# Stage D of a decoder kernel in another order: earlier first scores, scores two units ahead, projections behind attend

## The diff under test

In each pair's stage D the first scores (units 0 and 1) are issued after four projections and six of the eight v products, where they followed five projections and all of v. In the loop PE's order becomes turn(u), scores(u+2), attend(u), projection u+6, then accumulate and back; it was scores(u+1), accumulate, turn(u), projection u+5, back, attend(u). DVE normalises a unit ahead of its rope rather than behind it, and ACT copies the transposes ahead of the swap. Projections use banks 0 and 1 alone, so that each waits for the rope two before it; the first four had banks of their own. The sums of the exponentials get four places instead of two. One more head pair is turned back inside the loop (five, where it was four).

```diff
--- before.py
+++ after.py
@@ -277,7 +277,7 @@
         D_sw = sb("D_sw", [128, 2, TOK])
         D_qk = even([128, 2, 2, TOK])
         D_mx, D_nb = sb("D_mx", [128, 2, 2, 2]), sb("D_nb", [128, 2, 2, 2])
-        D_sum, D_rs = sb("D_sum", [128, 2, 2, 2]), sb("D_rs", [128, 2, 2, 2])
+        D_sum, D_rs = sb("D_sum", [128, 4, 2, 2]), sb("D_rs", [128, 2, 2, 2])
         D_p = even([128, 2, 2, KEYS])
         D_pT = even([128, 2, 2, KEYS])
         D_ao = even([128, HP, TILES, 128])
@@ -1008,12 +1008,12 @@
 
 
         UNITS = ROWS * HP
-        AHEAD = 5
-        FREE = UNITS - 4
+        AHEAD = 6
+        FREE = UNITS - 5
 
         def proj_bank(n):
 
-            return n if n < 4 else n % 2
+            return n % 2
 
         def back_bank(hp):
             return 2 if hp >= UNITS - FREE and hp % 2 else 0
@@ -1033,8 +1033,8 @@
             def project(hp, kind):
 
                 n = 2 * hp + kind
-                if n >= 4:
-                    pe.wait_ge(*D_t_ok(p, n - 1 if n >= 6 else n - 3))
+                if n >= 2:
+                    pe.wait_ge(*D_t_ok(p, n - 1))
                 pe.matmul(ps[:, proj_bank(n), :], D_w[:, kind, 128 * hp:128 * hp + 128], D_xT[:], start=True, stop=True)\
                   .then_inc(D_pr_ps.sem, 1)
 
@@ -1077,15 +1077,13 @@
                     mm = pe.matmul(o[:, 64:128], pT[2], v[1], start=False, stop=True)
                 mm.then_inc(D_o_ps.sem, 1)
 
-            for n in range(2 * TILES):
-                if n % 2 == 0:
-                    project(*divmod(n // 2, 2))
-
+            def values(n):
                 if n >= 2:
                     pe.wait_ge(*D_v_sb(p, n - 1))
                 t, half = divmod(n, 2)
                 pe.matmul(ps[:, 6 + half, :], D_xT[:, 128 * t:128 * t + 128], D_wv[:, 512 * half:512 * half + 512],
                           start=True, stop=True).then_inc(D_v_ps.sem, 1)
+
             def back(hp):
 
                 pe.wait_ge(*D_t_ok(p, 2 * HP))
@@ -1105,23 +1103,35 @@
                                    start=hp == 0 and t == 0, stop=hp == HP - 1 and t == TILES - 1)
                 mm.then_inc(D_wo_ps.sem, 1)
 
-            for n in range(TILES, AHEAD):
-                project(*divmod(n, 2))
-            pe.wait_ge(*D_t_ok(p, 4))
+            project(0, 0)
+            project(0, 1)
+            values(0)
+            values(1)
+            project(1, 0)
+            values(2)
+            values(3)
+            project(1, 1)
+            values(4)
+            values(5)
+            scores(0)
+            scores(1)
+            project(2, 0)
+            values(6)
+            values(7)
+            project(2, 1)
             pe.wait_ge(*D_v_sb(p, 2 * TILES))
-            scores(0)
             for u in range(UNITS):
-                if u + 1 < UNITS:
-                    scores(u + 1)
+                turn(u)
+                if u + 2 < UNITS:
+                    scores(u + 2)
+                attend(u)
+                if u + AHEAD < 2 * HP:
+                    project(*divmod(u + AHEAD, 2))
                 early = u - FREE
                 if early >= 1:
                     accumulate(early - 1)
-                turn(u)
-                if u + AHEAD < 2 * HP:
-                    project(*divmod(u + AHEAD, 2))
                 if early >= 0:
                     back(early)
-                attend(u)
             for hp in range(UNITS - FREE, HP):
                 back(hp)
                 accumulate(hp - 1)
@@ -1140,9 +1150,7 @@
                     ins = act.activation(D_sw[dst, kind, :], ps[src, proj_bank(n), :], ACT.Copy, scale=-1.0)
                 ins.then_inc(D_sw_ok.sem, 1)
 
-            for n in range(2 * TILES):
-                if n % 2 == 0:
-                    swap_halves(*divmod(n // 2, 2))
+            def values(n):
                 act.wait_ge(*D_v_ps(p, n + 1))
                 act.activation(D_v[:, n // 2, 512 * (n % 2):512 * (n % 2) + 512], ps[:, 6 + n % 2, :], ACT.Copy)\
                     .then_inc(D_v_sb.sem, 1)
@@ -1150,12 +1158,12 @@
             def exps(u):
                 act.wait_ge(*D_nb_ok(p, u + 1))
                 act.wait_ge(*D_pT_ps(p, max(u - 1, 0)))
-                act.wait_ge(*D_o_sb(p, max(u - 1, 0)))
+                act.wait_ge(*D_o_sb(p, max(u - 3, 0)))
                 for hh in range(2):
                     for t, keys in ((0, slice(0, 128)), (1, slice(128, KEYS))):
                         ins = act.activation(D_p[:, u % 2, hh, keys], ps[:, 2 + 2 * (u % 2) + hh, keys], ACT.Exp,
                                              bias=D_nb[:, u % 2, t, hh:hh + 1], scale=DH ** -0.5,
-                                             accum_out=D_sum[:, u % 2, t, hh:hh + 1])
+                                             accum_out=D_sum[:, u % 4, t, hh:hh + 1])
                 ins.then_inc(D_exp.sem, 1)
 
             def pT_copy(u):
@@ -1168,15 +1176,27 @@
                 act.wait_ge(*D_wo_ps(p, max(hp - 1, 0)))
                 act.activation(D_aT[:, hp % 2, :], ps[:, back_bank(hp), :], ACT.Copy).then_inc(D_aT_sb.sem, 1)
 
-            for n in range(TILES, AHEAD):
-                swap_halves(*divmod(n, 2))
+            swap_halves(0, 0)
+            swap_halves(0, 1)
+            values(0)
+            values(1)
+            swap_halves(1, 0)
+            values(2)
+            values(3)
+            swap_halves(1, 1)
+            values(4)
+            values(5)
             exps(0)
+            values(6)
+            values(7)
+            swap_halves(2, 0)
+            exps(1)
             for u in range(UNITS):
-                if 1 <= u and u - 1 + AHEAD < 2 * HP:
+                pT_copy(u)
+                if u - 1 + AHEAD < 2 * HP:
                     swap_halves(*divmod(u - 1 + AHEAD, 2))
-                pT_copy(u)
-                if u + 1 < UNITS:
-                    exps(u + 1)
+                if u + 2 < UNITS:
+                    exps(u + 2)
                 if u >= FREE:
                     aT_copy(u - FREE)
             for hp in range(UNITS - FREE, HP):
@@ -1209,21 +1229,24 @@
                 hp, r = heads_of(u)
                 dve.wait_ge(*D_o_ps(p, u + 1))
                 link(dve.reciprocal(D_rs[:, u % 2].rearrange("p t h -> p (t h)"),
-                                    D_sum[:, u % 2].rearrange("p t h -> p (t h)")))
+                                    D_sum[:, u % 4].rearrange("p t h -> p (t h)")))
                 dst = D_ao[:, hp, 2 * r:2 * r + 2, :].rearrange("p t (h d) -> p h t d", d=DH)
                 rs = D_rs[:, u % 2].rearrange("p t h -> p h t").unsqueeze(3).to_broadcast([128, 2, 2, DH])
                 dve.tensor_tensor(dst, ps[:, 6:8, KEYS:512].rearrange("p h (t d) -> p h t d", d=DH), rs, ALU.mult)\
                    .then_inc(D_o_sb.sem, 1)
 
-            for n in range(AHEAD):
+            for n in range(3):
                 rope_parts(*divmod(n, 2))
             maxima(0)
+            rope_parts(1, 1)
+            maxima(1)
+            rope_parts(2, 0)
             for u in range(UNITS):
-                if u + 1 < UNITS:
-                    maxima(u + 1)
-                if 1 <= u and u - 1 + AHEAD < 2 * HP:
+                if u + 2 < UNITS:
+                    maxima(u + 2)
+                normalise(u)
+                if u - 1 + AHEAD < 2 * HP:
                     rope_parts(*divmod(u - 1 + AHEAD, 2))
-                normalise(u)
             dve.wait_ge(*D_wo_ps(p, HP))
             link(dve.tensor_tensor(ysum[:], ps[:, 1, :].rearrange("p (t c) -> p t c", c=DIM), x3[:], ALU.add))
             layernorm(x4, 3, x4_ok)
```

## The computation

```python
q = xn @ Wq
k, v = jnp.split(xn @ Wkv, 2, axis=-1)
q, k, v = map(to_heads, (q, k, v))
q = apply_rope(pos, q)
k = apply_rope(pos, k)
sim = jnp.einsum('bhid,bhjd->bhij', q * SCALE, k)
sim = jnp.where(causal_mask, neg, sim)
attn = jax.nn.softmax(sim, axis=-1)
out = jnp.einsum('bhij,bhjd->bhid', attn, v)
return out.transpose(0, 2, 1, 3).reshape(b, n, INNER) @ Wo
```

## The kernel as it stood

| what | value |
|---|---|
| median of three runs | 1104.02 us (1102.61 to 1108.49) |
| the profiled execution | 1106.17 us, span 1104.4 us |
| busy: PE, DVE, ACT, POOL | 81%, 56%, 42%, 24% of the span |
| mean granted PE clock | 0.875 of full speed |
| second pair, stage D, 468 to 494 us | PE busy 20.74 of 26.00 us, clock 0.85 |
| second pair, stage D, 494 to 544 us | PE 46.98, DVE 45.22, ACT 39.05, POOL 26.59 of 50.00 us, clock 1.00 |
| second pair, stage D, 544 to 563 us | PE 16.01, DVE 6.21, ACT 10.08 of 19.00 us, clock 1.00 |
| L1064, six transposes of a unit | 0.85 us |
| L1047 and L1055, scores of a unit | 0.38 and 0.93 us |
| L1194 and L1196, DVE's part of one rope | 1.38 (two) and 0.69 us |
| L1140, ACT's part of one rope | 1.19 us (two) |
| L1164, copy of a unit's transposes | 0.81 us |
| L1202, L1203, maxima of a unit | 0.42 and 0.68 us |
| L1205, the maxima scaled | 0.17 us at least, 0.48 median, 1.28 at most |
| L1156, exponentials of a unit | from 505.50 to 507.21 us in one unit |

### One profiled run, no edit

How to read it: one execution, slowest core, us unless ns; L and a number is a source line. 1 busy time by engine, 2 the same in 40 slices (tenths; PEclk the granted TensorE clock), 3 DMA queues, 4 the chain that set the end, 5 groups by cost and what they waited for, 6 DMA issues and landing times. The chain is left out here.

```text
span 1104.4 us, 15841 instructions
## 1 busy us (share of the span) xinstructions
PE 895.5 (81%) x5600; PEld 676.7 (61%) x5600; DVE 616.8 (56%) x1485; ACT 468.8 (42%) x1133; POOL 266.6 (24%) x231
## 2 busy tenths in 40 slices
PE   5986998789867997789867998879886658788865
PEld 3865876546655875746655886736673436556653
DVE  3547554479647464459746574358923233369724
ACT  2422322377625222268634421366743203367632
POOL 3003012255231002155421001144501011244301
PEclk8967986899989896989998995989996858889988
DMA  8100000000000000000000000000000000000000
GB/s 302 63 1 10 1 1 10 10 1 1 1 1 2 12 1 10 11 1 1 2 1 1 10 1 10 1 1 1 1 1 0 10 0 1 0 1 1 1 1 10
DMA packets 11136, 13.73 MB, mean 12 GB/s; under 512 B 1318, under 2 KB 9900, under 8 KB 10668
## 3 DMA queue, kind: packets, MB, share of 16 engines
q1 hardware_dynamic: 11052, 12.66, 3.3%
HBM read 11.61 MB, written 1.05 MB: 11 GB/s over the span
## 5 line engine op out<-in xcount | busy, mean ns | idle before, releaser
L1495 POOL TENSOR_TENSOR rstd<-rstd,minus_half 128x2 f32<-128x2 f32 (+1 forms) x48 | 37.8, 789 | 337.8 <-DVE rstd L1658 337.8
L1156 ACT ACTIVATE even<-ps,D_nb 128x128 f32<-128x128 f32 (+1 forms) x256 | 104.1, 422 | 21.4 <-DVE D_nb L1205 21.4
L1245 POOL TENSOR_TENSOR even<-even 128x512 f32<-128x512 f32 x64 | 81.2, 1268 | 106.3 <-issue 97.2
L1194 DVE TENSOR_TENSOR even<-ps,sin_sb 32x512 f32<-32x512 f32 x128 | 87.1, 681 | 31.3 <-ACT D_sw L1140 29.0
L1238 POOL TENSOR_TENSOR even<-D_sw,sin_sb 64x512 f32<-64x512 f32 x64 | 81.2, 1269 | 58.2 <-ACT D_sw L1140 52.8
L1164 ACT ACTIVATE even<-ps 128x768 f32<-128x768 f32 x64 | 51.9, 811 | 78.7 <-PE ps L1064 78.7
L1140 ACT ACTIVATE D_sw<-ps 32x512 f32<-32x512 f32 x128 | 75.5, 590 | 15.2 <-PE ps L1038 13.4
L1064 PE MATMUL ps<-pack_A_sb,even 128*128 128x128 f32 x384 | 56.3, 285 | 28.1 <-ACT even L1156 15.0
L1038 PE MATMUL ps<-even,D_w_sb 128*128 128x512 f32 x128 | 73.4, 658 | 3.5 <-ACT even L1132 3.5
L496 PE MATMUL ps<-odd 96*128 96x33 f32 x512 | 68.8, 292 | 7.9 <-DVE x L571 7.7
L496 PEld LDWEIGHTS ps<-odd 96*128 96x128 f32 x512 | 67.0, 210 | 11.5 <-DVE x L571 5.5
(11 more groups left out here) (257 smaller groups left out, 1926.5 us busy)
## 6 DMA issues: line engine op xcount, KB each, us to landing
C_wi_sb<-in_C_wi SPq DMA_DIRECT2D x1, 2048.0 KB, 7.8
C_wo_sb<-in_C_wo SPq DMA_DIRECT2D x1, 2048.0 KB, 12.2
x<-in_x SPq DMA_DIRECT2D x5, 256.0 KB, 2.8
ctx<-in_ctx SPq DMA_DIRECT2D x4, 256.0 KB, 2.9
D_w_sb<-in_D_w SPq DMA_DIRECT2D x1, 1024.0 KB, 13.9
out<-ysum SPq DMA_DIRECT2D x4, 256.0 KB, 2.3
even<-in_F_w SPq DMA_DIRECT2D x2, 256.0 KB, 3.3
D_wv_sb<-in_D_wv SPq DMA_DIRECT2D x1, 512.0 KB, 14.5
```

What stands on the lines that cost most here:

```text
L1156: ins = act.activation(D_p[:, u % 2, hh, keys], ps[:, 2 + 2 * (u % 2) + hh, keys], ACT.Exp, bias=D_nb[:, u % 2, t, hh:hh + 1], scale=DH ** ...
L1194: dve.tensor_tensor(rows(D_t[dst, kind, 1, :]), rows(ps[src, bank, :]), sin[src, :].unsqueeze(1).to_broadcast([32, ROWS, SEQ]), ALU.mult)
L1245: pool.tensor_tensor(D_qk[:, hp % 2, kind, :], D_t[:, kind, 0, :], D_t[:, kind, 1, :], ALU.add)\
```

## Forecast, written ahead of the run

Stage D has the engines to itself four times, between stages that wait for it, so its gains reach the end: 4 x (4.8 + 1.4 + 1.6) = 31 us less, so 1073 us, between 1058 and 1088.

## Timing with the edit

Faster: a run takes 2.5% less time than it did.

The changed kernel takes 1077.20 us (median, 1072.76 to 1079.90) against 1103.78 us for the kernel before: a ratio of 0.9752, with a 95% interval of 0.9724 to 0.9780. It is faster by 2.5%. The profiled execution's span fell from 1104.4 to 1077.1 us.

The account below looks back on a forecast made before the run.

Parts of the forecast that it names:

- head: Stage D up to unit 1's turn: first scores directly follow the second rope sum, 4.8 us less in each pair.
- middle: Units 1 to 11 of stage D: PE's wait for normalise goes, 4.53 us a unit become 4.4, 1.4 us per pair.
- tail: Last units of stage D: scores fill PE's copy wait in three units, one more back inside loop; 1.6 us per pair.
- The other side: Stage D's loop waits on ACT and DVE, 5.1 us in twelve units, 7 us per pair, 1130 us; slower: chance 0.03.

## Review

### Why the prediction was right, and where its steps failed

The forecast was 1073 us (1058 to 1088), and the kernel takes 1077.2. Direction and size were right, but the sum of 31 us came together from three terms of which each was off: 4.8, 1.4 and 1.6 us in each pair were forecast for head, middle and tail, and 2.4, 4.7 and 0.2 were measured in the mean (the tail with the products behind it). That they add up to nearly the same is luck.

The main cause of the measured gain is one that the forecast did not price: in the kernel before, DVE's scaling of the softmax maxima, 0.17 us alone, was held up to 1.28 us until a running GpSimd instruction ended, and normalise and the next unit's transposes stood behind it. Where the reordering moved it, the scaling takes 0.37 us. Freeing this scaling alone in the kernel before, by letting it read PSUM, took ten middle units from 45.9 to 48.5 us down to 43.31 in every pair and the kernel from 1106.77 to 1091.83 us, with no order changed. That is 14.6 of the 18.8 us which the change gained in the middle of its four passages, and half of the 28.95 us by which stage D became shorter. The other half is the head (9.5), the order in the middle (4.2), and tail and end together (0.7).

- *Middle: 4.53 us a unit become 4.4, 1.4 us in each pair.* The change took it to 4.22 us and gained 3.7 us in each of the first two pairs, 5.1 and 6.2 in the others. The step that failed is that the middle was priced from one pair and from PE's waits, with the wait put down to normalise's place behind the rope. The mean of that pair (4.53) hid units of 4.30 and of 4.97 us, with a short and a long scaling, and the other pairs were not read: in the last two most units took 4.88 to 4.90 us. DVE's own work, put at about as much as PE's 4.2 us, counted the hold as work: over ten units of that pair DVE was busy for 42.08 us, and for 37.58 with the scaling freed. For the order itself the term was right: with the scaling freed in both kernels, the two orders are 4.33 and 4.22 us a unit, 0.11 apart where 0.13 was forecast.
- *Head: unit 1's transposes 4.8 us earlier in each pair.* In the pair from which this was read they came 2.2 us earlier, and by the transposes of unit 2 only 1.3 us were left. The mean of the four pairs by then was 2.4, because the last two gained 2.6 and 4.3: there the kernel before had run the unit between its first two turns at a granted clock of 0.57 and 0.50, in 6.79 and 7.64 us, and in 5.74 at 0.70 in the first two pairs. That the first scores can follow the second rope's sum held, and so did the wait of a projection for the fourth rope. What was mis-sized is the way to the second unit: PE idled 1.41 us for the copy of the first transposes, which ACT makes behind a second unit's exponentials, and the next turn waited 0.65 us behind a scaling of 1.25. PE's granted clock had a mean of 0.79 from the first turn to the second, where it was 0.70 before. With the new order of the head alone and the loop of before, in which one unit's exponentials come first, the head took 123.97 us in sum, 3.55 less than in the changed kernel.
- *Tail: 1.6 us in each pair.* It was 0.2 for the tail and the products with Wo behind it. The units did get shorter, by 5.13 us in sum. But scores were left to fill the wait for the copy in two of the three units only: in the third PE idled 0.90 us there, where it had idled 0.46, since the back transposes that stood in this wait before had moved behind attend. And the claim that one more set of back transposes is taken inside the loop failed: in the new order these stand behind the last attend, as they did before. The end became 1.12 us longer in each pair. Loosening a wait of these transposes for a copy that they do not need gave 0.56 back; that the other half comes from a product which now stands ahead of them is read from the order and was not tried.
- *The other side: a loop of 5.1 us through two projection banks and later exponentials.* It did not come. Undoing DVE's part of the change alone showed how near such a loop lies, though: with rope ahead of normalise again, a unit took 6.0 us, and up to 7.9 where the granted clock was lower as well, and the kernel 1179.28 us.

PE's clock, for the head. The windows from the turn of unit 0 to that of unit 1 (busy times, then the granted clock), kernel before, second pair:

```profile
489.11:494.85 5.74, 5.74 (x31) 4.09 (x31) 0.60 (x2) 3.60 (x11) 0.91 (x1) 0.70 0.00 0
```

Changed kernel, second pair:

```profile
482.36:489.43 7.07, 5.66 (x32) 3.86 (x31) 5.35 (x11) 6.11 (x21) 4.18 (x4) 0.79 0.01 2
```

Kernel before with the scaling freed, first and third pair:

```profile
231.71:238.25 6.54, 6.54 (x31) 4.61 (x31) 0.60 (x2) 3.60 (x11) 1.27 (x1) 0.60 0.01 1
...
739.79:744.12 4.33, 4.29 (x30) 2.92 (x30) 0.60 (x2) 3.38 (x11) 0.00 (x0) 1.00 0.02 4
```

The last two lines hold the same work: 4.33 us at the full clock and 6.54 at a mean of 0.60. So the low clock costs 2.2 us in this unit, and the changed kernel still pays a part of that. In both of these pairs PE had idled ahead of the unit (busy for 17.07 of 22.06 us, and for 17.32 of 22.52, from the beginning of the stage), so what made the clock fall in one and not in the other is not settled.

### What to carry to other kernels

Before reordering engines, list the durations of each small instruction one by one and not by their mean: where a 0.17 us step shows lengths up to that of another engine's instruction, it is waiting inside, and the profile books the wait as busy time. Read all passages of a loop, since the same code can fall into another rhythm in each; and when one engine's order is turned around, the other engines' orders have to be turned with it, because this change with DVE's part left out took 1179.28 us, 102 more than with it.

### What the runs showed of the hardware

A DVE instruction that scales 128x4 fp32 numbers from SBUF to SBUF was held by a GpSimd instruction that already ran: in the kernel before 37 of 64 took longer than 0.25 us, up to 1.28, and all 37 ended with a GpSimd instruction; so did all 55 such scalings of the changed kernel. No scaling that began beside a running GpSimd instruction ended clearly before it (40 began so in the kernel before, 55 in the changed one). A reciprocal of 128x4 numbers, also from SBUF to SBUF, was not held: all 64 took 167 to 180 ns in the kernel before, and 11 of them ran wholly inside a GpSimd instruction. With its source in PSUM the scaling took 161 to 164 ns in all 64 cases, also in the midst of a GpSimd product. The Trainium skill, in "SBUF — State Buffer", section "Who interferes with whom", says that a DVE instruction in a two-port mode and a GpSimd instruction take a shared pair of ports in turn, each for its whole length, and counts tensor_scalar among those that can enter such a mode; the trace agrees, with 37 of 37 ends, but shows neither the ports nor the mode. Its "VectorE: DVE Perf Modes", section "Why PSUM operands drop a tier", says that a PSUM operand rules out the two-port mode; the constant 161 to 164 ns agrees.

The same hold stands outside stage D, in both kernels, and the change left it there. Between stages D and E of the first passage of the changed kernel:

```profile
312.71 7.23 POOL L527 TENSOR_TENSOR even<-even,pack_A_sb 128x2048 f32<-128x2048 f32 x2
...
312.77 7.25 DVE L1686 TENSOR_SCALAR x<-ysum,mv,rstd 128x128 f32<-128x128 f32 x2 [0.33 <-POOL rstd L1518]
...
320.08 0.69 PE L1284 MATMUL ps<-pack_A_sb,x 128*128 128x128 f32 x2 [7.14 <-DVE x L1686]
```

Two instructions of the layer normalisation, 0.34 us each alone, take 3.66 and 3.68 us here beside GpSimd instructions of 3.64 us, and PE idles 7.14 us for them. The second passage shows the same 7.14 us, in the kernel before too. What the kernel would gain without this wait was not tried.

That so small an instruction is caught in this way, and that it cost about 15 us in a kernel of 1100, was not expected.
